# Self-attention scores on 32-row tiles, routing in five groups, results scattered by block

### Which function is being tuned?

```
xn = rmsnorm(x, w_ln1)
q, k, v = xn @ Wq.T, xn @ Wk.T, xn @ Wv.T        # 16 heads of 16
h = softmax(causal(q k^T / 4)) v                  # per sequence of 64
x = x + h @ Wo.T
xn = rmsnorm(x, w_ln2)
logits = xn @ Wr.T                                # 8 experts
top_logits, top_idx = top_k(logits, 2); probs = softmax(top_logits)
y[e] = Wd[e] @ (silu(Wg[e] @ xn) * (Wu[e] @ xn))  # inner width 512
x = x + sum over the two chosen experts of probs * y[e]
```

### Which lines change?

- Scores: keys of a pair of heads are put side by side once, as they leave the projection (`kexp` is now 128 columns per sequence and 32 rows hold one pair). The scores of a tile are 16 matmuls on 32 rows by 64 columns with 128 moving columns, in place of 4 on 128 rows with 512. One set of score banks remains; softmax handles all 16 heads in one operation each.
- Routing: five groups of 3, 2, 1, 1 and 1 tiles; transposes, logits and ranks move into the loop. Rows are written unnormed, with two extra columns: the row of the token's own result and its first expert. The normalisation is done per block in the feed-forward, as a scale in the silu and in the product.
- Results: GpSimd works out, for each row of a block, where it belongs, and an indirect transfer per block scatters the 128 results to the token's order. The sixteen gathers become eight plain loads.

```diff
-GROUP = NT // 2
+GROUPS = ((0, 3), (3, 5), (5, 6), (6, 7), (7, 8))
...
+            for k in range(4):
+                sp.wait_ge(sent[k], 16 * turns[k])
+            for t in range(NT):
+                sp.dma_start(y_two[t], results[OWN + 2 * P * t:OWN + 2 * P * (t + 1), :].rearrange("(p j) d -> p (j d)", j=2)
+                             ).then_inc(ld_xg[t // 2], 16)
...
                 for oc in range(KC):
-                    bank = Y[2 * (t % 2) + oc]
-                    pe.matmul(bank[:, :], ident_b[:, :], causal[:, :].unsqueeze(1).broadcast_to([P, 8, SQ]),
-                              start=True, stop=False, skip_group_check=True)
-                    for b in range(2):
-                        c = SQ * (2 * t + b)
-                        ins = pe.matmul(bank[64 * b:64 * (b + 1), :], qT2[:, oc, c:c + SQ],
-                                        kexp[:, t % 2, b, oc, :], start=False, stop=True, skip_group_check=True)
+                    for r in range(4):
+                        for b in range(2):
+                            c = SQ * (2 * t + b)
+                            d = slice(32 * r, 32 * (r + 1))
+                            ins = pe.matmul(Y[r][64 * b:64 * (b + 1), P * oc:P * (oc + 1)], qT2[d, oc, c:c + SQ],
+                                            kexp[d, 2 * t + b, oc, :], start=False, stop=True, skip_group_check=True)
...
-            for t in range(NT + 1):
...
+                if t == 7:
+                    ranks(1)
+                if t >= 2:
+                    x1_transposes(t - 2)
+                if t >= 1:
+                    self_out(t - 1)
+                if t == 5:
+                    ranks(0)
...
+                if t >= 2:
+                    route(t - 2)
                 if t + 2 < NT:
                     self_scores(t + 2)
...
-                act.activation(silu_buf[:, i % 2, :], Y[i % 2][:, :], ACT.Silu).then_inc(S["silu"], 1)
+                act.wait_ge(S["xg_rstd"], i + 1)
+                act.activation(silu_buf[:, i % 2, :], Y[i % 2][:, :], ACT.Silu,
+                               scale=row_rstd[:, i % 4:i % 4 + 1]).then_inc(S["silu"], 1)
...
-                    dve.tensor_copy(kT2[:, oc, HALF * hf:HALF * (hf + 1)], (Y, R)[hf][2 + oc][:, :]).then_inc(S["k2"], 1)
-                dve.wait_ge(S["k2"], 2 * hf + 2)
-                if hf == 0:
-                    key_blocks(0)
-                    key_blocks(1)
+                    keys = (Y, R)[hf][2 + oc][:, :].rearrange("p (b k) -> p b k", b=8)
+                    dve.tensor_tensor(kexp[:, 8 * hf:8 * hf + 8, oc, :].rearrange("p b (j k) -> p b j k", j=2),
+                                      keys.unsqueeze(2).broadcast_to([P, 8, 2, SQ]),
+                                      in_pair[:, :].unsqueeze(1).unsqueeze(3).broadcast_to([P, 8, 2, SQ]),
+                                      ALU.mult).then_inc(S["k2"], 1)
...
-            scatter(0, range(2 * GROUP))
-            scatter(1, range(2 * GROUP))
-            for k in range(4):
-                pool.wait_ge(st_y[k], 16 * turns[k])
-            for t in range(NT):
-                for j, y in enumerate((y0, y1)):
-                    n = 2 * t + j
-                    pool.indirect_dma_start(y[:, t, :], None, rows,
-                                            bass.IndirectOffsetOnAxis(ap=slot[:, n:n + 1], axis=0)).then_inc(ld_y[t // 2], 16)
+            def row_scale(i):
+                c = slice(i % 4, i % 4 + 1)
+                pool.wait_ge(S["xg_sq"], i + 1)
+                link(pool.tensor_scalar(row_eps[:, c], row_sq[:, c], 1.0 / DM, EPS, ALU.mult, ALU.add))
+                pool.tensor_tensor(row_rstd[:, c], row_eps[:, c], neg_half[:, 0:1], ALU.pow).then_inc(S["xg_rstd"], 1)
...
+                link(pool.tensor_scalar(row_note[:, c], xg[i % 4][:, DM + 1:RW], expert, xg[i % 4][:, DM:DM + 1],
+                                        ALU.is_equal, ALU.add))
+                link(pool.tensor_scalar(row_note[:, c], row_note[:, c], note[:, NT + i % 4:NT + i % 4 + 1], None, ALU.max))
+                link(pool.tensor_copy(send_to[:, i:i + 1], row_note[:, c]))
...
+                pool.indirect_dma_start(results, bass.IndirectOffsetOnAxis(ap=send_to[:, i:i + 1], axis=0),
+                                        y_out[:, i % 4, :], None).then_inc(sent[i % 4], 16)
+
+            for i in range(BLOCKS):
+                row_scale(i)
+                row_results(i)
+                if i >= 2:
+                    send(i - 2)
```

More of the change, by code:

```diff
@@ L46 @@
 SMALL = 9 * 16
+RW = DM + 2
+OWN = 514
 BLOCKS = NB * SQ * 2 // P + NE - 1
@@ L125, in build @@
         extra_row = sb("extra_row", [P, EXTRA], I32)
+        note, note_i = sb("note", [P, NT + 4]), sb("note_i", [P, NT + 4], I32)
+        send_to = sb("send_to", [P, BLOCKS], U32)
+        row_sq, row_eps, row_rstd, row_note = (sb(n, [P, 4]) for n in ("row_sq", "row_eps", "row_rstd", "row_note"))
         xT_h = sb("xT_h", [P, KC, NB * SQ], F32R)
@@ L157, in build @@
         mask_u8 = reg_e[:, 0:256].bitcast(U8)
-        x1 = reg_a[:, 0:2048].rearrange("p (t d) -> p t d", t=NT)
-        attn_raw = reg_a[:, 2048:4096]
+        x1_rows = reg_a[:, 0:NT * RW].rearrange("p (t d) -> p t d", t=NT)
+        x1 = x1_rows[:, :, 0:DM]
+        attn_raw = reg_a[:, NT * RW:NT * RW + 2048]
         xl = qT[:, :].rearrange("p (k n) -> p k n", k=KC)
         W = [reg_c[:, 0:3072], reg_c[:, 3072:6144], reg_d[:, 0:3072], reg_e[:, 0:3072]]
-        xg = [reg_d[:, 3072 + DM * i:3072 + DM * (i + 1)] for i in range(4)]
+        xg = [reg_d[:, 3072 + RW * i:3072 + RW * (i + 1)] for i in range(4)]
         xgT = [reg_e[:, 3072 + DM * i:3072 + DM * (i + 1)] for i in range(4)]
@@ L167, in build @@
         y_out = kT[:, 1024:2048].rearrange("p (s n) -> p s n", s=4)
-        y0 = reg_a[:, 2048:4096].rearrange("p (t d) -> p t d", t=NT)
-        y1 = reg_b[:, :].rearrange("p (t d) -> p t d", t=NT)
-        zeros = reg_e[:, 2048:2048 + DM]
+        y_two = [r[:, 2 * DM * t:2 * DM * (t + 1)] for r in (attn_raw, reg_b) for t in range(NT // 2)]
+        zeros = reg_e[:, 2048:2048 + RW]
         nb = norm_buf
         qT2 = qT[:, :].rearrange("p (k n) -> p k n", k=KC)
-        kT2 = kT[:, :].rearrange("p (k n) -> p k n", k=KC)
-        kexp = reg_e[:, :].rearrange("p (s b k n) -> p s b k n", s=2, b=2, k=KC)
+        kexp = reg_e[:, :].rearrange("p (b k n) -> p b k n", b=NB, k=KC)
         vexp = reg_d[:, :].rearrange("p (b g n) -> p b g n", b=NB, g=8)
@@ L186, in build @@
         aw_l = aw[:, :, 1, :].rearrange("p w (k n) -> p w k n", k=KC)
[L188 to L192, removed]
+        rows = nc.dram_tensor("rows", (SLOTS, RW), F32).ap()
+        results = nc.dram_tensor("results", (OWN + 2 * NB * SQ, DM), F32).ap()
+        Y_all = ctx.enter_context(nc.psum_tensor("banks", [P, 4 * BANK], F32))
+        Y = [Y_all[:, BANK * i:BANK * (i + 1)] for i in range(4)]
+        R = [ctx.enter_context(nc.psum_tensor(f"bank{i}", [P, BANK], F32)) for i in range(4)]
         def y_tile(t):
             return Y[t // 2][:, DM * (t % 2):DM * (t % 2 + 1)]
+        logit_at = [R[0][:, 0:NE]] * (NT - 2) + [Y[2][:, 0:NE], Y[3][:, 0:NE]]
+        rank_at = [b[:, 8 * VW + NE:8 * VW + NE + 2 * NE * (n - m)] for b, (m, n) in
+                   zip((R[2], Y[0], Y[0], R[2], R[3]), GROUPS)]
+        count_at = R[1][:, DM:DM + NE]
+        wo2_at = [R[3][:, 0:DM]] * (NT - 1) + [R[1][:, 0:DM]]
+        hT_at = [R[3][:, 0:DM]] * (NT - 1) + [Y[3][:, 0:DM]]
+        x1T_at = [R[3][:, DM:2 * DM]] * (NT - 1) + [Y[1][:, 0:DM]]
         def f(ap):
@@ L206, in build @@
         ld_xg = [sem(f"ld_xg{i}") for i in range(4)]
-        st_y = [sem(f"st_y{i}") for i in range(4)]
+        sent = [sem(f"sent{i}") for i in range(4)]
         cleared = sem("cleared")
@@ L315, in _ @@
             weights(3, 3)
-            for g in range(2):
-                sp.wait_ge(scattered[g], 16 * 2 * GROUP)
+            sp.wait_ge(scattered[0], 16 * 2 * 5)
+            sp.wait_ge(scattered[1], 16 * 2 * 3)
             for i in range(4):
@@ L446, in attend @@
             def attend(L, n, banks):
+                if L is L0 and step_is(n, 0):
+                    pe.wait_ge(ld["ctx_tok"], 16)
                 pe.wait_ge(L["pt_a"], n.count(1, 1))
@@ L701, in self_scores @@
             def self_scores(t):
[L704 to L705 removed]
+                pe.wait_ge(S["k2"], 2 * (t // 4) + 2)
                 pe.wait_ge(S["q2"], 2 * (t // 4) + 2)
[L707 to L717 removed]
+                if t >= 1:
+                    pe.wait_ge(S["s2_sub"], t)
+                for r in range(4):
+                    pe.matmul(Y[r][:, 0:DM], ident_b[:, :], causal[:, :].unsqueeze(1).broadcast_to([P, 4, SQ]),
+                              start=True, stop=False, skip_group_check=True)
+                for oc in range(KC):
+                    for r in range(4):
+                        for b in range(2):
[3 more added lines that the diff above has]
```

(189 more changed lines are left out.)

164 lines of the change are left out of this document (72 added, 92 removed).

### What did one profiled run look like?

The page is one execution under the profiler, slowest core; times in us unless marked ns, Lnnn a source line. Parts: engine busy times, 40 slices in busy tenths (PEclk is TensorE's granted clock), DMA queues, the critical chain, the costliest instruction groups (busy, mean ns, idle before and its releaser), DMA issues.

```text
span 705.4 us, 12321 instructions
## 1 busy us (share of the span) xinstructions
PE 602.9 (85%) x4823; PEld 485.6 (69%) x4823; DVE 366.6 (52%) x751; ACT 314.0 (45%) x640; POOL 242.8 (34%) x263
## 2 busy tenths in 40 slices
PE   1798999999999887999999879799734999999920
PEld 0687999999998875878888767366632666666610
DVE  5467677777767784545555566555431333222213
ACT  2588788787775363544444312434320222222100
POOL 4355555455443231242222255762072000000044
PEclk9999999999999999999999979899856999999975
DMA  9995000002000030000000000200232699999524
GB/s 330 380 367 201 3 1 2 1 1 99 39 1 2 0 130 21 2 1 1 0 0 1 1 1 0 90 1 1 113 149 68 223 308 318 320 318 317 192 62 132
DMA packets 31874, 74.05 MB, mean 105 GB/s; under 512 B 3536, under 2 KB 23248, under 8 KB 28112
## 3 DMA queue, kind: packets, MB, share of 16 engines
q1 hardware_dynamic: 28960, 68.10, 27.4%
q0 software_dynamic: 1536, 4.20, 1.9%
q10 hardware_dynamic: 1328, 1.05, 0.5%
HBM read 56.69 MB, written 16.65 MB: 104 GB/s over the span
## 4 chain that ended last, share of the span: by engine, by line
PE 69%; DVE 13%; POOL 8%; ACT 4%; issue 2%; DMA 2%; POOLq 0%; DVEq 0%; SPq 0%; ACTq 0%
PE bank L846 11%; PE bank L420 10%; PE bank L421 8%; PE bank L422 8%; PE bank L866 6%; PE bank L452 5%; POOL rnorm L1628 3%; PE bank L488 3%; PE bank L716 2%; PE bank L651 2%; DVE norm_buf L1280 2%; DVE sumsq L1276 2%; PE bank L809 2%; PE bank L430 1%; PE bank L856 1%
## 5 line engine op out<-in xcount | busy, mean ns | idle before, releaser
L1604 POOL TENSOR_TENSOR probs<-probs,srec 128x512 f32<-128x512 f32 x32 | 33.5, 1046 | 102.2 <-DVE srec L1369 72.3
L1280 DVE TENSOR_TENSOR norm_buf<-norm_buf,rnorm 128x512 f32<-128x512 f32 x64 | 42.7, 688 | 48.8 <-POOL rnorm L1628 48.8
L1158 ACT ACTIVATE ctxT<-bank 128x512 f32<-128x512 f32 x23 | 13.8, 598 | 115.7 <-PE bank L846 115.7
L1249 DVE TENSOR_TENSOR act_r<-bank,act_r 128x512 fp32r<-128x512 f32 x64 | 41.0, 683 | 42.8 <-ACT act_r L895 42.6
L420 PE MATMUL bank<-w_r,act_r 128*128 128x256 f32 x192 | 58.4, 304 | 3.8 <-POOL w_r L1610 3.4
L1628 POOL TENSOR_TENSOR rnorm<-sumsq_eps,neg_half 128x4 f32<-128x4 f32 (+1 forms) x48 | 58.8, 1225 | 3.8
L1748 POOL DMA_INDIRECT reg_a<-rows,slot x8 | 7.6, 953 | 146.4 <-DMA rows<-kT 144.2
L421 PE MATMUL bank<-w_r,act_r 128*128 128x256 f32 x192 | 54.0, 282 | 0.0
L422 PE MATMUL bank<-w_r,act_r 128*128 128x256 f32 x192 | 53.9, 281 | 0.0
L895 ACT ACTIVATE norm_buf<-bank 128x512 f32<-128x512 f32 x64 | 38.4, 600 | 28.3 <-PE bank L422 28.3
L895 ACT ACTIVATE qT<-bank 128x512 f32<-128x512 f32 x36 | 21.4, 599 | 64.8 <-PE bank L422 64.6
(11 more groups left out here) (247 smaller groups left out, 1682.6 us busy)
## 6 DMA issues: line engine op xcount, KB each, us to landing
reg_c<-in_gu SPq DMA_DIRECT2D x12, 1024.0 KB, 5.6
rows<-reg_e SPq DMA_DIRECT2D x1, 10240.0 KB, 33.2
reg_c<-in_dn SPq DMA_DIRECT2D x12, 512.0 KB, 6.3
reg_d<-in_gu SPq DMA_DIRECT2D x6, 1024.0 KB, 5.7
reg_e<-in_gu SPq DMA_DIRECT2D x5, 1024.0 KB, 5.8
reg_c<-in_wo SPq DMA_DIRECT2D x2, 2048.0 KB, 12.1
reg_d<-in_dn SPq DMA_DIRECT2D x6, 512.0 KB, 6.6
reg_d<-rows SPq DMA_DIRECT2D x23, 128.0 KB, 3.3
```

What stands on the lines that cost most here:

```text
L1249: dve.tensor_tensor(ac_l[:, :, t:t + 4, half].rearrange("p h t q -> p t h q"), bank[:, :].rearrange("p (t h q) -> p t h q", t=4, h=2), f(a ...
L1280: dve.tensor_tensor(raw[:, j, :, :], raw[:, j, :, :], rnorm[:, j, :].unsqueeze(2).broadcast_to([P, 4, HD]), ALU.mult).then_inc(L0["scaled" ...
```

### How fast was the old version?

| what | value |
|---|---|
| median of three runs | 711.42 us (709.81 to 714.65) |
| the profiled execution's own time | 707.17 us |
| its span | 705.4 us |
| PE busy | 602.9 us (85%) |
| DVE busy | 366.6 us (52%) |
| ACT busy | 314.0 us (45%) |
| POOL busy | 242.8 us (34%) |
| chain of waits: PE, DVE, POOL | 69%, 13%, 8% |
| DMA traffic | 74.05 MB |

### Did it help?

Change in run time: -5.9%.

The changed kernel takes 671.15 us (median of four executions, 665.28 to 672.28) against 712.64 us before: a ratio of 0.9412, 95% interval 0.9351 to 0.9472. The profiled execution took 665.28 us, with a span of 663.5 us. PE is busy 585.1 us (88%), DVE 359.8, ACT 324.4 and POOL 261.1.

The account below looks back on a forecast made before the run. The prediction took three stretches as waits on something other than TensorE, and the expert blocks as bound by TensorE. Savings of 3 + 15 + 13 less 2 us gave 29 us off 712.64, so 682 us, range 670 to 695.

Parts of the forecast that it names:

- The keys: Ahead of the first product with the values: four multiplies of 1024 elements replace VectorE's 4.89 us key build, saving 3 us.
- The loop: Self-attention loop over the tiles: transposes and logits come in, score matmuls shrink, counted as zero.
- Between loop and experts: Last product with the values to first expert matmul: 34 us become 19 with less routing and fewer scatters, saving 15 us.
- The tail: After the last block's results: one scatter and plain loads make 12 us in place of 25, saving 13 us.
- The blocks: Expert blocks, bound by TensorE: GpSimd's new work of about 4.5 us fits in a block; 2 us added for contention.
- The rival by which each block would grow by 1.5 us: 23 expert blocks: GpSimd's serial chain or the scatters beside busy transfers give back 34 us, ending at about 717 us.

### Why was the prediction right in direction and short in size?

The main cause of the gain of 41 us is that three stretches, in which TensorE waited for something else, were cut: 11.7 us ahead of the self-attention loop, 15.7 us between the loop and the experts, and 13.3 us in the tail behind the last expert block (10.5, 15.3 and 12.6 us by a second profile of the changed kernel). Putting back the old keys and scores alone brought the first stretch to 39.4 us (28.0 changed, 39.7 before); the old stores and gathers alone brought the tail to 30.2 us (16.4 changed, 29.6 before); two routing groups in place of five cost 5 to 6 us of the middle one (24.0 against 18.2 and 18.7).

The prediction of 682 us, with a range of 670 to 695, held the measured 671.15 near its lower end; run again later, the kernel took 668.71 us, just below the range. It foresaw a gain of 29 us.

- **The keys, 3 us foreseen, 11.7 measured: the step that failed.** The prediction took one link of the chain, VectorE's 4.89 us of key building, and set the new multiplies against it. It left out what stood behind that wait in TensorE's queue. The third tile's scores had to run ahead of the first product with the values, and because TensorE had just idled 3.64 us they ran at 1.2 GHz and took 4.96 us. It also left out that the first two tiles' scores, ahead of the wait, would shrink from 2.57 to about 1.08 us each, 3.0 us together. The sum is 4.89 + 4.96 + 3.0 = 12.9 us, less 2.2 us of transposes and copies (444.29 to 446.53) that the wait used to hide: 10.6 us of the 11.7. The other 1.1 us are not the change's: the projections ahead of the first scores took 14.8 us before and 13.4 after, with a mean clock of 0.80 and 0.89, but in the second profile of the changed kernel they took 14.6 at 0.79, and there the stretch is 10.5 us shorter than before. Old keys and old scores were put back together, so the split between them is read from the chain. The new multiplies cost the chain nothing: they take the place of copies that were there anyway. Order was not the reason: with the old keys and the scores merely issued later, the first product started after 32.5 us, but the loop grew from 45.4 to 58.9 us, and the kernel took 686.1.
- **The loop, zero foreseen, 0.0 measured, but not by the sum given.** The prediction set smaller scores against the transposes and logits that moved in. The scores did shrink by 1.5 us a tile, from 2.57 to 1.07, and what moved in costs 0.76 (transposes 0.22, logits 0.54). But the scores also moved behind the product with the values, and no longer fill the wait for ScalarE's 1.09 us of copies, in which TensorE now idles 0.74 us. So a tile in the middle of the loop takes 6.57 us, where it took 6.33. From the first product to the third it is 11.3 us where it was 12.1, and from there to the last one 32.3 where it was 31.5: the two cancel. With the old scores, placed ahead of that product, the loop took 46.8 us, between the 45.4 and 48.3 of the changed kernel's two profiles. That the sum came out at zero is luck. "Tiling speeds up TensorE but not PSUM evacuation", says the Trainium skill's page TensorEngine Tiling (Array Packing), under PSUM Bottleneck. This trace agrees: in most tiles of the loop TensorE idles 0.74 us for ScalarE's copies out of PSUM, where its results lie.
- **Between loop and experts, 15 us foreseen, 15.7 measured, with a misread row.** The prediction took 524.38 us for GpSimd's first scatter and had sixteen behind the loop to save on. It was the ninth: the first group's eight were issued from 513.63 to 522.79 us, beside TensorE's work and off the chain, so eight stood in it. With two groups in place of five the kernel took 676.0 us, so the number of groups gives about 5 us, since four scatters in place of eight, 1.26 us apart, follow the last slots. That the last four tiles' transposes and logits now run tile by tile gives nothing: done together behind the loop, with two groups, the kernel took 675.2 us against 676.0 with two groups alone. The other 10 us are read from the chains, not separately tested: before, the first group's routing stood behind the loop (3.9 us, 506.17 to 510.09), the normalisation stood in the chain (2.5 us), and TensorE did the second group's transposes and products at 1.2 GHz (2.54 and 3.60 us, where the same work behind the loop took 0.96 and 1.70 us).
- **The tail, 13 us foreseen, 13.3 measured: the reason held, its sizes cancel.** One scatter and eight plain loads replace sixteen gathers issued 1.26 us apart. The scatter was foreseen at 4.6 us, with the issue counted twice: the last gather's 3.62 us to landing begin with its issue, at 697.30 us. It took 2.40. Against that, 5.6 us of VectorE's weighting and adding (655.38 to 660.96) now stand behind the loads of the first half, where 1.9 us (700.95 to 702.86) stood behind the last gather; the prediction left that out. That 13 was met so closely is luck.
- **The blocks, 2 us lost foreseen, 0.3 measured.** GpSimd needs 2.73 us a block, not 4.5, and with plain stores put back for the scatters the blocks took 137.4 us against 137.0. The rival by which each block would grow by 1.5 us did not happen.

### What carries over to other kernels?

Price a wait of TensorE with all that queues behind it: the work that must still run before the next useful product, and that work at the clock the wait leaves. When a block of indirect transfers stands at the end of a stage with nothing beside it, count the issues, not the bytes, and look for an engine that idles in the stage ahead. Shorter matmuls inside a loop pay only as far as no wait, here the one for ScalarE's copies, opens up in their place; what they give must be read from the loop's period.

### What did the runs show of the hardware that was not expected?

The same scores, 4096 columns over all matmul records, took 2.02 us as eight records of 512 columns on 128 rows and 0.62 us as 32 records of 128 columns on 32 rows: 3.3 times faster at the same clock, after a causal preload of like cost. The Trainium skill's page TensorEngine Tiling (Array Packing) says under Key Properties that different tiles can load weights and multiply in parallel, and lists under Available Configurations two tiles of 128 x 64 and eight of 32 x 64. The trace agrees: eight records of 512 columns over the whole array took 3.44 us in the expert blocks, at the same clock, against the 2.02 and 0.62 us, so the two forms gain 1.7 and 5.5 times on it. By those tile counts the step from two tiles to eight would give at most four times, as an estimate; 3.3 were had.

The last scatter landed in 2.41 us before the change, in 2.80 and 3.00 us with two groups, in 3.49 and 3.71 us in the two profiles of the changed kernel, and in 4.75 to 5.50 us in three of its variants (old scores in either order, old results). While it landed, the transfers were 0.25 to 0.31 busy in the first three of these runs and 0.52 to 0.65 in the other five; in the changed kernel, a weight load issued at 493.35 us landed 12.3 us later, while the scatter was under way (503.37 to 506.86). Whether the weight loads are the reason was not tested.

In two executions of one kernel the clock was 1.00 and 0.52 over the 6 us from the first product with the values, which took 1.85 and 3.01 us. Ahead of it both look alike: TensorE was busy 1.09 of 2.80 us, at a clock of 1.00. What decides between them stays open.
